# Node stage of the first sweep in pairs of chunks, and a chunk's sums placed by TensorE

## The edit

The node stage runs in every second step, for the 512 nodes of two chunks (`odd(m)`), with its buffers single instead of double. TensorE clears 264 columns of the bank with one bf16 product of zeros and accumulates each block's sums at its offset, read into registers of TensorE; VectorE adds the bank to `acc` once per chunk. The load of x moves to the end of a step of the SyncE queue, for odd chunks.

```diff
-    v.tensor_copy(g["pos"][:, :], g["spot"][:, :]).then_inc(w["tables"], 1)
+    v.tensor_scalar(g["pos"][:, :], g["spot"][:, :], float(-back), 0.0, ALU.add, ALU.max).then_inc(w["tables"], 1)
...
+def odd(m):
+
+    return m is not None and m.n % 2 == 1
...
 (SyncE, one step)
-                        if p0:
-                            m = p0
...
-                            at = spot(sp, x_reg, g, m.c)
-                            wait(sp, s["x1"], m.c - 1)
-                            sp.dma_start(x[m.j][:, :, :], rows_at(a["x"], at)).then_inc(x_in[m.j], 16)
...
+                        if odd(f):
+                            m = f
+                            at = spot(sp, x_reg, g, m.c, ND)
+                            wait(sp, s["x1"], m.h)
+                            sp.dma_start(x[:, :, :], rows_at(a["x"], at)).then_inc(x_in, 16)
...
 (TensorE, the sums)
-                        wait(pe, added, (c - 1) * BPC)
+                        wait(pe, added, c - 1)
+                        load_offsets(pe, pe_regs, g, c)
+                        pe.matmul(sums[j][:, 0:SPAN], zeros[0:1, 0:P], zeros[:, :], start=True, stop=True, skip_group_check=True)
                         for b in range(BPC):
+                            off = inside(pe, pe_regs[b])
                             for k in range(b * SUB, (b + 1) * SUB):
-                                mm = pe.matmul(sums[j][:, b * WIN:(b + 1) * WIN], hs[bk.k][:, k, :], hot[j][:, k, :],
-                                               start=(k % SUB == 0), stop=(k % SUB == SUB - 1))
+                                mm = pe.matmul(sums[j][:, bass.ds(off, WIN)], hs[bk.k][:, k, :], hot[j][:, k, :],
+                                               start=False, stop=True, skip_group_check=True)
                         mm.then_inc(sums_ready, 1)
...
-                        if p1:
+                        if odd(p1):
                             turn_own(p1)
                             first_product(p1)
                             second_product(p1)
-                        if p2:
+                        if odd(p2):
                             by_source(p2)
                             by_target(p2)
...
 (VectorE, the adds)
-                        load_bases(v, dve_regs, g, bk.c)
-                        for b in range(BPC):
-                            at = window(v, dve_regs[b])
...
-                            wait(v, added, bk.c * BPC + b)
-                            v.tensor_tensor(g["acc"][:, bass.ds(at, WIN)], g["acc"][:, bass.ds(at, WIN)],
-                                            sums[bk.j][:, b * WIN:(b + 1) * WIN], ALU.add).then_inc(added, 1)
+                        load_span(v, sum_reg, g, bk.c)
+                        nodes = g["acc"][:, bass.ds(window(v, sum_reg), SPAN)]
+                        wait(v, sums_ready, bk.c + 1)
+                        if bk.n % 2 == 0:
+                            wait(v, s["u_ps"], bk.h)
+                        wait(v, added, bk.c)
+                        v.tensor_tensor(nodes, nodes, sums[bk.j][:, 0:SPAN], ALU.add).then_inc(added, 1)
```

More of the change, by code:

```diff
@@ L68 @@
 MW = MT * P
+NT = 2 * MT
+ND = NT * P
 STEPS = 7
@@ L426, in spread_starts, with spot @@
     pe.wait_ge(w["tables"], 7)
-def spot(eng, reg, g, c):
+def spot(eng, reg, g, c, width=MW):
     eng.load([reg], g["pos"][0:1, bass.ds(c, 1)])
-    return eng.snap(reg, min_val=0, max_val=NP - MW)
+    return eng.snap(reg, min_val=0, max_val=NP - width)
+def odd(m):
+    return m is not None and m.n % 2 == 1
 def onehot_op(v, g, out, c, op=ALU.is_equal):
@@ L535, in gin_sweeps @@
         xg, hg = ([st.sb(f"{x}{u}", [P, GT, D]) for u in range(4)] for x in ("xg", "hg"))
-        h0n, zT = st.sb("n_h0", [P, MT, D]), st.sb("n_zT", [P, MW])
+        h0n, zT = st.sb("n_h0", [P, NT, D]), st.sb("n_zT", [P, ND])
         mg = [moment_buffers(st, g, f"mg{u}", GT) for u in range(2)]
-        mr, m0 = moment_buffers(st, g, "mr", COLS), moment_buffers(st, g, "m0")
+        mr, m0 = moment_buffers(st, g, "mr", COLS), moment_buffers(st, g, "m0", NT)
         hot = st.two("hot", [P, COLS, WIN])
[L540 to L544, removed]
-        sums = [st.ps(f"sums{j}") for j in range(2)]
[L546 to L551, removed]
+        x, r, A, y, h2, hn = (st.sb("n_" + k, [P, NT, D]) for k in ("x", "r", "A", "y", "h2", "hn"))
+        u, hT, q, kq, cq = st.sb("n_u", [P, ND]), st.sb("n_hT", [P, ND]), st.sb("n_q", [P, ND]), st.sb("kq", [P, ND]), st.sb("cq", [1, ND])
+        zeros = st.sb("zeros", [1, SPAN], BF16)
+        m1, m2 = moment_buffers(st, g, "m1", NT), moment_buffers(st, g, "m2", NT)
+        sums = [st.ps(f"sums{j}") for j in range(2)]
+        zy_ps, u_ps, t_ps, a_ps, qk_ps, c_bank = (st.ps(k) for k in ("zy_ps", "u_ps", "t_ps", "a_ps", "qk_ps", "c_bank"))
+        c_ps = c_bank[0:1, 0:ND]
+        bank = [qk_ps, c_bank]
         capped = hs[3][0:1, :, :].rearrange("p k d -> p (k d)")[:, 0:NBLK + NCH]
@@ L555, in gin_sweeps @@
         idx_in, gathered = ([st.sem(f"{k}_{n}") for n in range(4)] for k in ("idx_in", "gathered"))
-        x_in, r_out, a_out, q_out = st.sem2("x_in"), st.sem2("r_out"), st.sem2("a_out"), st.sem2("q_out")
+        x_in, r_out, a_out, q_out, zero_ready = (st.sem(k) for k in ("x_in", "r_out", "a_out", "q_out", "zero_ready"))
         hot_ready, sums_ready, added = st.sem("hot_ready"), st.sem("sums_ready"), st.sem("added")
@@ L566, in gin_sweeps @@
         weights_in, spot_ready = g["weights_in"], g["spot_ready"]
-        dve_regs = [nc.vector.alloc_register(f"gin_win{b}") for b in range(BPC)]
+        sum_reg = nc.vector.alloc_register("gin_span")
+        pe_regs = [nc.tensor.alloc_register(f"gin_win{b}") for b in range(BPC)]
         x_reg, r_reg, a_reg = (nc.sync.alloc_register(f"gin_{k}") for k in ("x_spot", "r_spot", "a_spot"))
@@ L586, in gin_sweeps @@
         raw_row = lambda n, k: raw0[:, k, :] if n == 0 else raw1[:, k, :] if n == 1 and k < AHEAD else hs[n % 4][:, k, :]
-        rows_at = lambda rows, at: rows[bass.ds(at, MW), :].rearrange("(t p) d -> p t d", p=P)
+        rows_at = lambda rows, at: rows[bass.ds(at, ND), :].rearrange("(t p) d -> p t d", p=P)
+        tiles = lambda t: t.rearrange("p (t d) -> p t d", t=NT)
+        each = lambda t: [t[:, k, :] for k in range(NT)]
+        nc.vector.memset(zeros[:, :], 0.0).then_inc(zero_ready, 1)
+        nc.vector.wait_ge(zero_ready, 1)
         with nc.Fori(0, span + 1, WIN):
@@ L605, in step @@
                             sp.dma_start(idx[a1.k][:, :], src[bass.ds(a1.c, 1)].rearrange("a p k -> p (a k)")).then_inc(idx_in[a1.k], 16)
-                        if p0:
-                            m = p0
-                            if m.at == 0:
-                                sp.wait_ge(w["tables"], 7)
-                            at = spot(sp, x_reg, g, m.c)
-                            wait(sp, s["x1"], m.c - 1)
-                            sp.dma_start(x[m.j][:, :, :], rows_at(a["x"], at)).then_inc(x_in[m.j], 16)
+                        if f and f.at == 0:
+                            sp.wait_ge(w["tables"], 7)
                         if f and f.at is not None and f.at < len(groups):
@@ L615, in step @@
                                 node_rows(G)
-                        if a5:
+                        if odd(a5):
                             m = a5
[L618 to L626, removed]
@@ L627, in step @@
-                        if r4:
-                            m = r4
[L629 to L632, removed]
+                            at = spot(sp, a_reg, g, m.c, ND)
+                            wait_alone(sp, w["tables"], a_out, 16 * m.h)
@@ new lines, in step @@
+                            wait(sp, s["a_sb"], m.h + 1)
+                            sp.dma_start(rows_at(arow, at), A[:, :, :]).then_inc(a_out, 16)
+                            wait_alone(sp, w["tables"], q_out, 32 * m.h)
+                            wait(sp, s["k_sb"], m.h + 1)
+                            sp.dma_start(qk[:, bass.ds(at, ND)], kq[:, :]).then_inc(q_out, 16)
+                            wait(sp, s["c_sb"], m.h + 1)
+                            sp.dma_start(ck[:, bass.ds(at, ND)], cq[:, :]).then_inc(q_out, 16)
@@ new lines, in step @@
+                        if odd(r4):
+                            m = r4
+                            at = spot(sp, r_reg, g, m.c, ND)
+                            wait_alone(sp, w["tables"], r_out, 16 * m.h)
+                            wait(sp, s["r"], m.h + 1)
+                            sp.dma_start(rows_at(res, at), r[:, :, :]).then_inc(r_out, 16)
+                        if odd(f):
[3 more added lines that the diff above has]
+                            sp.dma_start(x[:, :, :], rows_at(a["x"], at)).then_inc(x_in, 16)
@@ L636, in _ @@
                     sp.wait_ge(lists_again, 64)
[L637 to L640, removed]
+                    sp.wait_ge(r_out, 16 * (NCH // 2))
+                    sp.wait_ge(a_out, 16 * (NCH // 2))
+                    sp.wait_ge(q_out, 32 * (NCH // 2))
```

(185 more changed lines are left out.)

3 lines of the change are left out of this document (1 added, 2 removed).

## The computation

```python
h = relu(layernorm(x))                       # in front of each layer
# layer 0
neigh = segment_sum(h[src], dst, N)
rst = (1 + eps) * h + neigh
x = x + relu(relu(rst @ W1 + b1) @ W2 + b2)
# layer 1, on h = relu(layernorm(x))
hn = layernorm(h) * gamma + beta
t = gelu(concat(hn[src], edge_attr) @ Wt + bt)
attn = sum((t @ Wk + bk) * (hn[dst] @ Wq + bq)) * edge_weight / sqrt(D)
a = segment_softmax(attn, dst)
out = x + gelu(segment_sum(a * (t @ Wv + bv), dst, N))
```

## The kernel as it stood

| | |
|---|---|
| median of three runs | 4569.81 us |
| profiled execution | 4559.2 us, its span 4556.7 us |
| first sweep, with the head | to about 2095 us, granted TensorE clock about 0.52 of full |
| second sweep | from about 2095 us, granted clock about 0.95 |
| busy over the span | TensorE 77%, GpSimd 68%, VectorE 43%, ScalarE 35% |

### Its profile

How to read it: one execution, slowest core, us unless ns; L and a number is a source line. 1 busy time by engine, 2 the same in 40 slices (tenths; PEclk the granted TensorE clock), 3 DMA queues, 4 the chain that set the end, 5 groups by cost and what they waited for, 6 DMA issues and landing times. The chain is left out here.

```text
span 4556.7 us, 82362 instructions
## 1 busy us (share of the span) xinstructions
PE 3527.6 (77%) x21008; PEld 2752.6 (60%) x21009; DVE 1980.2 (43%) x7552; ACT 1603.6 (35%) x3258; POOL 3084.2 (68%) x3340
## 2 busy tenths in 40 slices
PE   1467877777777777775888888888888888888887
PEld 1356655555555555553666767666666666676666
DVE  5333333333333333334545454554554544544544
ACT  5433322222222222223433333343343343343343
POOL 7467777777777777774766666666666666666662
PEclk5555555555555555556999998999999999999998
DMA  5223333323323233233443434344344344434342
GB/s 158 65 73 81 80 81 79 79 76 80 80 76 80 76 79 80 76 84 81 122 120 107 116 109 113 109 117 120 110 115 120 108 116 119 111 115 119 112 114 66
DMA packets 390329, 446.90 MB, mean 98 GB/s; under 512 B 111896, under 2 KB 314862, under 8 KB 390256
## 3 DMA queue, kind: packets, MB, share of 16 engines
q0 software_dynamic: 100352, 205.72, 18.1%
q1 hardware_dynamic: 276940, 233.83, 17.4%
q10 hardware_dynamic: 12964, 6.53, 0.5%
HBM read 387.58 MB, written 58.21 MB: 98 GB/s over the span
## 5 line engine op out<-in xcount | busy, mean ns | idle before, releaser
L513 POOL DMA_INDIRECT attention_t<-source_rows,attention_idx x1552 | 1527.3, 984 | 493.4 <-issue 493.1
L513 POOL DMA_INDIRECT gin_hs<-h_rows,gin_idx x1472 | 1407.5, 956 | 435.8 <-issue 435.2
L671 PE MATMUL gin_sums<-gin_hot,gin_hs 128*128 128x40 f32 x3136 | 674.4, 408 | 263.8 <-DMA gin_hs<-h_rows,gin_idx 146.9
L671 PEld LDWEIGHTS gin_sums<-gin_hot,gin_hs 128*128 128x128 f32 x3136 | 661.8, 325 | 340.1 <-issue 331.1
L1211 ACT ACTIVATE attention_tT<-attention_pre_ps 128x512 f32<-128x512 f32 x392 | 234.1, 597 | 916.3 <-PE attention_pre_ps L1095 915.2
L1095 PE MATMUL attention_pre_ps<-attention_evT,attention_w_edge 128*128 128x512 f32 x784 | 437.9, 643 | 2.6 <-DMA attention_evT<-in_edge_attr_cols 2.6
L895 DVE TENSOR_TENSOR acc<-acc,gin_sums 128x40 f32 x784 | 154.5, 197 | 618.6 <-PE gin_sums L671 520.1
L1117 PE MATMUL attention_sc_q<-attention_qw,attention_tT 128*128 x3136 | 415.9, 277 | 0.0
L1156 PE MATMUL attention_sum_ps<-attention_e_hot,attention_t 128*128 128x96 f32 x3136 | 406.4, 292 | 0.0
L1362 DVE TENSOR_TENSOR attention_masked<-attention_masked,attention_row_bank 128x80 f32<-128x80 f32 x784 | 126.6, 232 | 631.8 <-PE attention_row_bank L1142 625.7
L1156 PEld LDWEIGHTS attention_sum_ps<-attention_e_hot,attention_t 128*128 128x128 f32 x3136 | 390.2, 206 | 12.3 <-issue 0.2
(11 more groups left out here) (180 smaller groups left out, 5104.3 us busy)
## 6 DMA issues: line engine op xcount, KB each, us to landing
attention_evT<-in_edge_attr_cols SPq DMA_DIRECT2D x196, 512.0 KB
attention_t<-source_rows,attention_idx POOLq DMA_INDIRECT x1552
gin_hs<-h_rows,gin_idx POOLq DMA_INDIRECT x1472
attention_qw<-qk_cols SPq DMA_DIRECT2D x98, 160.0 KB
attention_cw<-qk_bias_cols SPq DMA_DIRECT2D x98, 132.0 KB
attention_fade<-fades SPq DMA_DIRECT2D x98, 132.0 KB
gin_x<-in_x SPq DMA_DIRECT2D x98, 128.0 KB, 2.2
residual_rows<-gin_r SPq DMA_DIRECT2D x98, 128.0 KB
```

What stands on the lines that cost most here:

```text
L513: gp.indirect_dma_start(out=out[:, k, :], out_offset=None, in_=rows[:, :], compute_op=op, in_offset=bass.IndirectOffsetOnAxis(ap=idx[:, k: ...
L671: mm = pe.matmul(sums[j][:, b * WIN:(b + 1) * WIN], hs[bk.k][:, k, :], hot[j][:, k, :], start=(k % SUB == 0), stop=(k % SUB == SUB - 1))
```

## Expected

The prediction took GpSimd's issue of row gathers to bound the first sweep, with the second untouched. 22 us gained at the start less 7 lost at the end made 15 us net: 4555 us, between 4538 and 4576.

## Timing with the edit

New time over old: 1.003, so close to no change.

The changed kernel takes 4577.86 us against 4567.09 us of the kernel before (medians of 42 runs each, measured together): the ratio is 1.003, with a 95% interval of 1.0021 to 1.0038. It is slower by 0.3%. The profiled executions have spans of 4568.8 and 4556.7 us.

The account below looks back on a forecast made before the run.

Parts of the forecast that it names:

- a chunk costs sixteen gathers at 1.25 us whatever TensorE and VectorE do: First sweep: a chunk's gathers take some 20.2 us regardless of other engines, so nearly all the change saves lies off the path.
- The start: First steps of the first sweep: fewer node passes ahead of normalizing edge rows and shorter adds; 22 us gained after queue loss.
- the queue: Load of x waits for the same step's node pass, ahead of the next index list; takes back part of about 30 us.
- My price of 18 us for a pass of 512 nodes: Node stage in the first steps: two passes estimated at 18 us each, 36 against 58 before, a gain of 22.
- The end: Last chunk's first product to last store: both passes grow about 9 us, less 2 for the shorter add; 7 us lost.
- Sums at register offsets cost nothing: TensorE's sums in the first sweep: no cost expected, since the second sweep runs 32 of them in 3.81 us.
- The rival that I named: Bunched node passes push TensorE's step past 20.2 us at low clock; gathers wait, about 4640 us; chance of slower 0.12.

## Review

### Why the prediction was wrong

I forecast 4555 us, 15 us faster, with a range up to 4576; the change is 0.3% slower, by 10.8 us in the medians.

**The main cause: VectorE holds GpSimd's gathers, and after the change it does so for longer.** The step that failed is the statement that a chunk costs sixteen gathers at 1.25 us whatever TensorE and VectorE do, which put the steady part at no change. GpSimd does bound the first sweep, and it waits for no other engine in the steady part, but a gather that starts during a VectorE operation with two SBUF operands takes up to 0.65 us longer than its usual 0.945. Summed between 300 and 2039 us, this held time was 13.9 us before and 29.3 us after; the difference of 15.4 us agrees with the 15.4 that the steady part lost, from the start of the tenth chunk's gathers to that of the last chunk's. With the column numbers of the one-hot operation (the comparison that builds the one-hot matrices) in PSUM, and nothing else changed, no gather was held at it, the held time fell to 7.8 us, and the second sweep began 20.9 us earlier. The Trainium skill, on the page "SBUF — State Buffer", section "Who interferes with whom", says that a VectorE instruction with two SBUF inputs contends with a GpSimd instruction that reads SBUF. The trace agrees for gathers, whose list of indices lies in SBUF: those that met the one-hot operation went from up to 1.59 us to at most 0.95 when one of its two inputs came from PSUM.

Half of the 15.4 us, 7.7, comes from the two additions of the node stage, the addition of x and the sum that is stored (4.1 to 11.8 us). There are half as many, but each lasts 0.69 and 0.66 us instead of 0.43 and 0.40, is met by a gather more often, and holds it longer. With the node stage left at 256 nodes they held 4.5 us. The other 7.7 us are at the one-hot operation, whose length did not change (0.83 us). What changed is when in the gathers' cycle of 1.25 us it falls: 43 gathers started while it ran before, 61 after.

How much of this is luck can be estimated. A held gather takes longer by what is left of the operation less 0.13 us, so the one-hot operation can hold for 0.7 us; spread evenly over the cycle it would cost 0.7 x 0.7 / (2 x 1.25) = 0.2 us a chunk, 17 us over 86 chunks. The 17.5 us after are that, and the 9.9 us before were less. The same estimate gives the two additions 5.7 us before and 10.2 after (measured: 4.1 and 11.8). So the longer additions account for some 4.5 of the 15.4 us, and the rest, some 11 us, is where the starts happened to fall. Why they fell so favourably before, and whether they do in every execution, was not tried: the held times are from one profiled execution of each kernel.

**The start: the right mechanism, half the size.** I counted 22 us gained there, because fewer node passes stand ahead of the normalization of the first chunks' rows: 30 in all, less some 8 for the queue, where the list of indices stands behind a load of x that waits for the node pass. The tenth chunk's gathers came only 9.8 us earlier. Up to 300 us, GpSimd's waits for lists grew from 9.8 to 53.4 us, while those for sums fell from 44.3 to 4.6. With the lists loaded one step earlier the waits for lists were gone and the gain was 22.0 us. So the queue took 12.2 us where I had counted 8, and the gain without it is 22 where I had counted 30. My price of 18 us for a pass of 512 nodes is not what made it smaller: a pass takes 12 to 13 us. Twice the nodes make its VectorE operations only some 1.6 times as long (0.43 to 0.69 us), and the granted clock over one such pass was 0.78, against 0.64 over one of 256 nodes; what either is worth was not tried. Which other term of the 30 us was too large stays open.

Both misses were needed for the wrong sign: -9.8 at the start, +15.4 in the steady part and +5.8 at the end make 11.4 us of the 12.1 between the spans. Without the 15.4 the kernel would have been faster by 4 us; with the full 22 at the start, the three terms would have added up to about nothing (-0.8).

**The end: right.** I counted 7 us lost between the last chunk and the second sweep, 9 for the longer passes less 2 for the add; it is 5.8. With the sums placed and the node stage left at 256 nodes, the end was 3.0 us shorter than before, so the pairs cost the other 8.8.

**Sums at register offsets cost nothing: right.** The 32 products of a chunk take 7.02 to 7.05 us before and 7.05 after at the low clock. The clearing product adds 0.34 us a chunk on an engine that waits for rows anyway, and with the placed sums alone, without the pairs, the kernel was not measurably slower than before (ratio 0.9987, 0.9970 to 1.0003).

**The rival that I named, TensorE's steps grown too long for the gathers, did not come.** Ahead of a chunk's sums TensorE waits 479 us for gathers after the change and 147 before, and its granted clock even rose. The windows of the first sweep, before and then after (length, busy us of TensorE, its weight loads, VectorE, ScalarE, GpSimd; granted clock):

```profile
300.00:2040.00 1740.00, 1295.80 (x4767) 996.73 (x4767) 611.53 (x2741) 494.52 (x1327) 1332.30 (x1464) 0.53 0.31 79
```

```profile
300.00:2040.00 1740.00, 1136.70 (x4279) 846.51 (x4279) 411.91 (x1629) 412.55 (x903) 1335.64 (x1450) 0.64 0.30 78
```

TensorE is busy 159 us less and VectorE 200 us less; GpSimd's busy time, which sets the pace, is 3 us more for 14 instructions fewer.

### What to carry to other kernels

When GpSimd's DMA issue bounds a stretch, look at the spread of its single instructions, not at their mean or their waits: held issues show as longer busy time, not as idle time. Then VectorE's operations with two SBUF operands are on the path although VectorE is busy for only a quarter of the time (412 of 1740 us here); half as many at 1.6 times the length held more (11.8 us instead of 4.1), and one operand in PSUM took the one-hot operation off it. And when a load is moved in an in-order queue, the loads behind it inherit its wait: put what feeds the bounding engine first.

### What the runs showed of the hardware

- A gather of 128 rows issued by GpSimd takes 0.94 us alone and up to 1.6 us when it starts during a VectorE operation on two SBUF operands: in the changed kernel, all 42 gathers held at the one-hot operation took longer by what was left of it less 0.12 to 0.13 us. A one-hot operation that starts 0.1 to 0.4 us into a gather neither holds it (0.94 us) nor is itself held (0.83 us), so the two meet only near a gather's start. When the operation began less than 0.1 us ahead of the gather, it was at times the operation that took longer (up to 0.89 us) and the gather did not.
- The same one-hot operation with one operand in PSUM takes the same time (0.82 us) and holds none of the 67 gathers that start while it runs.
- In bursts, with longer pauses between them, TensorE got a higher mean clock (0.64 of full instead of 0.53) while doing less: between 300 and 2040 us it was at the higher of its two levels (2.4 GHz) for 488 us, and for 92 before. The 32 products of a chunk's sums took 3.77 us where they fell into such a stretch (at 243 us) and 7.05 where they did not, as in most chunks. It bought nothing, since the gathers set the pace.
